# Sorting graph edges: three pieces of VectorE's work given to GpSimd and TensorE

## The diff under test

The rests of the turned rows and the sums of `land` run on GpSimd. GpSimd reads the turned rows from `xnT_f`, a new buffer of four tiles in SBUF that ScalarE fills by one more copy of each PSUM tile. GpSimd issues two scatters in each group, one group late, and the others after the last group. The two halves of a chunk number, before in two columns of PSUM that VectorE added, are accumulated by TensorE in one column with two matmuls. Some semaphores are merged, and `landed` is new.

```diff
-        part_w = sort_use("part_w_t", [128, PLACES], F32)
+        part_w = at("part_w_t", [128, 2, PLACES], F32, "work", 15872)
+        xnT_f = at("xnT_f_t", [128, 4, KD, NP], F32, "work", 16384)
...
+            def land(g):
+                in_chunks = lambda t: t.rearrange("p (j c) -> p j c", c=CHUNK)
+                pool.wait_ge(sort_ok, g + 1)
+                st.did(pool.tensor_tensor(part_w[:, g % 2], pieces[:, g % 2, 3], pieces[:, g % 2, 4], ALU.add))
+                st.did(pool.tensor_tensor(sort_sb[:, g, :, :, 0], in_chunks(pieces[:, g % 2, 0]), in_chunks(pieces[:, g % 2, 1]),
+                                          ALU.add))
+                st.join()
+                pool.tensor_tensor(sort_sb[:, g, :, :, 2], in_chunks(part_w[:, g % 2]), in_chunks(pieces[:, g % 2, 5]), ALU.add)\
+                    .then_inc(landed, 1)
+
+            def scatter(g, j):
+                pool.wait_ge(landed, g + 1)
+                pool.wait_ge(chunk_ok, g + 1)
+                pool.indirect_dma_start(
+                    out=sorted_edges, out_offset=bass.IndirectOffsetOnAxis(chunk_to[:, g, j:j + 1], 0),
+                    in_=sort_sb[:, g, j].rearrange("p c f -> p (c f)"), in_offset=None).then_inc(scattered, 16)
+
+            BESIDE = 2
             for g in range(GROUPS):
-                pool.wait_ge(sort_ok, g + 1)
-                pool.wait_ge(chunk_ok, g + 1)
-                for j in range(RUNS):
-                    pool.indirect_dma_start(...)
+                for t in TILES_OF[g]:
+                    pool.wait_ge(xnT_sb, t + 1)
+                    pool.tensor_tensor(xnT_lo[:, t, :, 0:NP], xnT_f[:, t % 4], xnT_hi[:, t, :, 0:NP].bitcast(F32),
+                                       ALU.subtract).then_inc(xnT_lo_ok, 1)
+                land(g)
+                for q in range(BESIDE * g - BESIDE, BESIDE * g):
+                    if q >= 0:
+                        scatter(q // RUNS, q % RUNS)
+            for q in range(BESIDE * GROUPS - BESIDE, GROUPS * RUNS):
+                scatter(q // RUNS, q % RUNS)
...
                 if t >= 2:
-                    pe.wait_ge(xnT_lo_ok, t - 1)
+                    pe.wait_ge(xnT_sb, t - 1)
...
                 for j in range(RUNS):
-                    m = pe.matmul(bank(4 + g % 2, 2, first=2 * j), reached[0:NB + 1, g % 2, j * 128:j * 128 + 128],
-                                  group_h[0:NB + 1, g, :], start=True, stop=True)
+                    for h in range(2):
+                        m = pe.matmul(bank(4 + g % 2, 1, first=j), reached[0:NB + 1, g % 2, j * 128:j * 128 + 128],
+                                      group_h[0:NB + 1, g, h:h + 1], start=(h == 0), stop=(h == 1))
...
-                after(act, chunk_ok, g - 1)
+                after(act, landed, g - 1)
...
                     act.wait_ge(xnT_ps, t + 1)
+                    if t >= 4:
+                        act.wait_ge(xnT_lo_ok, t - 3)
+                    A(xnT_f[:, t % 4].rearrange("p k n -> p (k n)"), bank(2 + t % 2, KD * NP), ACT.Copy)
                     A(xnT_hi[:, t, :, 0:NP], bank(2 + t % 2, KD * NP).rearrange("p (k n) -> p k n", k=KD), ACT.Copy)\
                         .then_inc(xnT_sb, 1)
...
-            def land(g):        # on VectorE: three sums of pieces, run_to, chunk_to
+            def chunk_places(g):
                 dve.wait_ge(chunk_ps, g + 1)
-                ends = bank(4 + g % 2, 2 * RUNS).rearrange("p (j h) -> p j h", h=2)
-                st.did(dve.tensor_tensor(run_to[:], ends[:, :, 0], run_row[:], ALU.add))
-                st.join()
-                dve.tensor_tensor(chunk_to[:, g], ends[:, :, 1], run_to[:], ALU.add).then_inc(chunk_ok, 1)
+                dve.tensor_tensor(chunk_to[:, g], bank(4 + g % 2, RUNS), run_row[:], ALU.add).then_inc(chunk_ok, 1)
...
-                for t in TILES_OF[g]:
-                    dve.wait_ge(xnT_sb, t + 1)
-                    dve.tensor_tensor(xnT_lo[:, t, :, 0:NP], bank(2 + t % 2, KD * NP).rearrange("p (k n) -> p k n", k=KD),
-                                      xnT_hi[:, t, :, 0:NP].bitcast(F32), ALU.subtract).then_inc(xnT_lo_ok, 1)
                 if g:
-                    land(g - 1)
-            land(GROUPS - 1)
+                    chunk_places(g - 1)
+            chunk_places(GROUPS - 1)
```

More of the change, by code:

```diff
@@ L333, in gps_layer @@
         run_row = s("run_row", [128, RUNS])
-        run_to = s("run_to", [128, RUNS])
         token = s("token", [128, TOPK * NB])
@@ L407, in gps_layer @@
             "reached_ok", "sort_in", "sort_ps", "sort_ok", "chunk_ps", "chunk_ok"))
-        scattered, table_ps = sem("scattered"), sem("table_ps")
+        scattered, landed, table_ps = sem("scattered"), sem("landed"), sem("table_ps")
         table_sb, side_out, xnT_lo_ok, w_hi_ok, w_lo_ok = (sem(n) for n in (
@@ L439, in gps_layer @@
             "var2_ok", "sd2_ok", "rstd2_ok", "xm_ok", "x2T_ps", "x2T_sb", "logit_ps"))
-        gap_ok, exp_ok, hotk_ok, route_ps, tile_ok = (sem(n) for n in (
-            "gap_ok", "exp_ok", "hotk_ok", "route_ps", "tile_ok"))
+        softmax_ok, hotk_ok, route_ps, tile_ok = (sem(n) for n in ("softmax_ok", "hotk_ok", "route_ps", "tile_ok"))
+        GAP_OK, EXP_OK = 1, 2
         logit_ok = sem("logit_ok")
@@ L585, in _ @@
             sp.wait_ge(chunk_ok, GROUPS)
-            sp.wait_ge(chunk_ps, GROUPS)
+            sp.wait_ge(landed, GROUPS)
             sp.wait_ge(zeros_out, 16)
@@ L726, in _ @@
             pool.wait_ge(zeros_out, 16)
-            for g in range(GROUPS):
-                pool.wait_ge(sort_ok, g + 1)
-                pool.wait_ge(chunk_ok, g + 1)
-                for j in range(RUNS):
-                    pool.indirect_dma_start(
-                        out=sorted_edges, out_offset=bass.IndirectOffsetOnAxis(chunk_to[:, g, j:j + 1], 0),
-                        in_=sort_sb[:, g, j].rearrange("p c f -> p (c f)"), in_offset=None).then_inc(scattered, 16)
+            def land(g):
[14 more added lines that the diff above has]
+            BESIDE = 2
+            for g in range(GROUPS):
+                for t in TILES_OF[g]:
[8 more added lines that the diff above has]
+                scatter(q // RUNS, q % RUNS)
             pool.wait_ge(table_sb, LOADS)
@@ L1424, in _ @@
                 copy_xm(t, t // 4 + 1)
-            act.wait_ge(gap_ok, 1)
-            A(wtmp[0:NP], wtmp[0:NP], ACT.Exp).then_inc(exp_ok, 1)
+            act.wait_ge(softmax_ok, GAP_OK)
+            A(wtmp[0:NP], wtmp[0:NP], ACT.Exp).then_inc(softmax_ok, 1)
             act.wait_ge(w2_in, 16 * NE)
@@ L1572, in _ @@
             step(dve.tensor_tensor(edge(place_h), by_col(place_i), by_col(place_j), ALU.add))
-            def land(g):
[L1575 to L1580, removed]
+            def chunk_places(g):
                 dve.wait_ge(chunk_ps, g + 1)
-                ends = bank(4 + g % 2, 2 * RUNS).rearrange("p (j h) -> p j h", h=2)
-                st.did(dve.tensor_tensor(run_to[:], ends[:, :, 0], run_row[:], ALU.add))
-                st.join()
-                dve.tensor_tensor(chunk_to[:, g], ends[:, :, 1], run_to[:], ALU.add).then_inc(chunk_ok, 1)
+                dve.tensor_tensor(chunk_to[:, g], bank(4 + g % 2, RUNS), run_row[:], ALU.add).then_inc(chunk_ok, 1)
             st.join()
@@ L1604, in _ @@
                     dve.tensor_tensor(res_shift[R], x_mean[R], rstd[R], ALU.mult).then_inc(scale_ok, 1)
-                for t in TILES_OF[g]:
-                    dve.wait_ge(xnT_sb, t + 1)
-                    dve.tensor_tensor(xnT_lo[:, t, :, 0:NP], bank(2 + t % 2, KD * NP).rearrange("p (k n) -> p k n", k=KD),
-                                      xnT_hi[:, t, :, 0:NP].bitcast(F32), ALU.subtract).then_inc(xnT_lo_ok, 1)
                 if g:
-                    land(g - 1)
-            land(GROUPS - 1)
+                    chunk_places(g - 1)
+            chunk_places(GROUPS - 1)
             dve.wait_ge(zeros_out, 16)
             dve.wait_ge(total_zero, 16)
+            dve.wait_ge(landed, GROUPS)
             heads = wkvT[:].rearrange("p k (h d) -> p (k h) d", d=HD)
@@ L1860, in _ @@
             st.join()
-            dve.tensor_tensor(wtmp[R], top_v[R, :, 1], top_v[R, :, 0], ALU.subtract).then_inc(gap_ok, 1)
+            dve.tensor_tensor(wtmp[R], top_v[R, :, 1], top_v[R, :, 0], ALU.subtract).then_inc(softmax_ok, 1)
             for k in range(TOPK):
@@ L1894, in _ @@
             st.did(dve.tensor_copy(slot_t[R], slot_q[R, 1]))
-            dve.wait_ge(exp_ok, 1)
+            dve.wait_ge(softmax_ok, EXP_OK)
             step(dve.tensor_scalar(wgt[R, 0, :], wtmp[R], 1.0, None, ALU.add))
```

## What the kernel has to compute

```python
xn = layernorm(x)                                # x: 3125 x 256, f32
hi, hj = xn[src], xn[dst]                        # 50000 edges
msg = silu(concat(hi, hj, edge_weight) @ mW1 + mb1)
msg = silu(layer_norm(msg, ln_g, ln_b) @ mW2 + mb2)
agg = segment_sum(msg, src, 3125)
y = silu(concat(xn, agg) @ uW1 + ub1) @ uW2 + ub2
x = x + xn + y + linear_attention(xn, Wqkv, Wout, bout)
x = x + top2_of_8_experts(layernorm(x), Wr, br, W1, b1, W2, b2)
```

## The kernel as it stood

| | |
|---|---|
| median of 3 runs | 1409.8 us (1403.49 to 1410.96) |
| the profiled execution | 1406.57 us, span 1404.8 us |
| busy over the span | TensorE 89%, VectorE 82%, ScalarE 64%, GpSimd 61% |
| sort stage, about 60 to 170 us | VectorE 12.72 of 13.53 us busy in two groups |
| scatters of the sort | 112, from 71.4 to 235.4 us |
| first use of the loaded table, by ScalarE | 288.0 us |
| ScalarE's copy of a turned tile (128x250) | 382 ns mean, 25 times |
| TensorE in the edge loop | 99% busy in nearly every slice from about 350 to 1100 us |

### One profiled run, no edit

One profiled execution on the slowest core, in us unless ns is written; L12 is line 12 of the kernel. 1 busy time (PEld: TensorE's weight loads), 2 busy tenths in 40 slices (PEclk: granted clock), 3 DMA queues, 4 the chain that ended last, 5 costly groups with the idle time before them and its releaser, 6 DMA issues.

```text
span 1404.8 us, 31979 instructions
## 1 busy us (share of the span) xinstructions
PE 1251.4 (89%) x8639; PEld 1124.4 (80%) x8640; DVE 1151.4 (82%) x2784; ACT 900.5 (64%) x1796; POOL 860.9 (61%) x960
## 2 busy tenths in 40 slices
PE   2688889988899999999999999999989857999990
PEld 1377778877899999999999999999976646888890
DVE  5999778843999999999999999999955787666662
ACT  0966444432778788878787887788844634666660
POOL 2178775033888888887788888887700115777761
PEclk7578899999999999999999999999999968999995
DMA  2931100022233333333333333333750163444448
GB/s 112 189 47 42 41 13 15 9 59 69 80 102 102 96 111 102 98 103 97 101 109 101 102 98 102 99 105 104 81 183 13 51 239 83 75 72 74 71 63 286
DMA packets 69786, 129.87 MB, mean 92 GB/s; under 512 B 22626, under 2 KB 43424, under 8 KB 69095
## 3 DMA queue, kind: packets, MB, share of 16 engines
q0 software_dynamic: 35408, 74.18, 22.6%
q1 hardware_dynamic: 33538, 51.70, 12.9%
q10 hardware_dynamic: 780, 3.24, 0.6%
HBM read 103.71 MB, written 25.22 MB: 92 GB/s over the span
## 4 chain that ended last, share of the span: by engine, by line
PE 77%; DVE 14%; DMA 4%; issue 2%; ACT 2%; DVEq 0%; ACTq 0%; SPq 0%; POOLq 0%
PE ps L1055 13%; PE ps L843 10%; PE ps L1033 7%; PE ps L1028 7%; PE ps L1045 7%; PE ps L1029 7%; DVE place_val_t L1598 2%; PE ps L1184 2%; PE ps L1213 2%; PE ps L1215 2%; PE ps L1214 2%; PE ps L1185 2%; PE ps L1186 2%; PE ps L909 2%; PE ps L1114 2%
## 5 line engine op out<-in xcount | busy, mean ns | idle before, releaser
L765 POOL DMA_INDIRECT msg_t<-dst_table,stage_idx x424 | 413.9, 976 | 119.9 <-issue 115.0
L1028 PE MATMUL ps<-w_hi_t,msg1T_hi_t 128*128 128x256 f32 x848 | 239.1, 304 | 0.0
L1348 ACT ACTIVATE msg1n_t<-msg_t,nw_b,nw_y 128x256 f32<-128x256 f32 x424 | 229.2, 589 | 0.0
L1029 PE MATMUL ps<-w_lo_t,msg1T_hi_t 128*128 128x256 f32 x848 | 221.8, 283 | 0.0
L1055 PE MATMUL ps<-msg_t,hot_t 128*125 128x256 f32 x848 | 218.3, 379 | 0.3 <-DVE hot_t L1759 0.3
L1336 ACT ACTIVATE msg1T_hi_t<-ps 128x512 fp32r<-128x512 f32 x212 | 126.8, 598 | 127.4 <-PE ps L843 125.5
L1732 DVE TENSOR_TENSOR agg_t<-agg_t,ps 125x256 f32 x424 | 172.9, 408 | 23.8 <-issue 19.2
L1033 PE MATMUL ps<-w_hi_t,msg1T_lo_t 128*128 128x256 f32 x848 | 171.3, 284 | 0.0
L1029 PEld LDWEIGHTS ps<-w_lo_t,msg1T_hi_t 128*128 128x128 f32 x848 | 163.3, 193 | 0.0
L1028 PEld LDWEIGHTS ps<-w_hi_t,msg1T_hi_t 128*128 128x128 f32 x848 | 162.0, 191 | 0.0
L1055 PEld LDWEIGHTS ps<-msg_t,hot_t 128*125 128x125 f32 x848 | 144.1, 187 | 14.1 <-issue 1.0
(11 more groups left out here) (373 smaller groups left out, 3062.7 us busy)
## 6 DMA issues: line engine op xcount, KB each, us to landing
near_rows<-row_list SPq DMA_DIRECT2D x42, 320.0 KB
w_sb_t<-in_L_ffn_W_dram SPq DMA_DIRECT2D x16, 512.0 KB, 8.5
msg_t<-dst_table,stage_idx POOLq DMA_INDIRECT x424, 2.8
res_t<-in_x_dram SPq DMA_DIRECT2D x1, 3125.0 KB
total<-zero_chunks_t SPq DMA_DIRECT2D x1, 3125.0 KB, 30.8
dst_table<-dst_stage SPq DMA_DIRECT2D x25, 125.0 KB
xm_table<-xm_t POOLq DMA_DIRECT2D x5, 625.0 KB, 7.6
sum_a_t<-total SPq DMA_DIRECT2D x5, 625.0 KB, 10.7
```

The lines of the kernel that those rows point to most:

```text
L765: pool.indirect_dma_start(out=msg1[:, k, j, :], out_offset=None, in_=dst_table, in_offset=bass.IndirectOffsetOnAxis(stage_idx[:, G * k + j ...
L1028: pe.matmul(o[j], part(msg1T_hi, j, c), w2_hi[:, c, :], start=(c == 0), stop=False)
L1029: pe.matmul(o[j], part(msg1T_hi, j, c), w2_lo[:, c, :], start=False, stop=False)
L1348: m = A(msg1n[:, (kl + 1) % 2, j, :], msg1[:, kk, j, :], ACT.Identity, bias=nw_b[:, kk, j:j + 1], scale=nw_y[:, kk, j:j + 1])
```

## Forecast, written ahead of the run

VectorE was taken to bound the sort; relieved, the round would fall from 6.76 to 6.0 us, set by three nearly equal engines. Thirteen groups at 0.75 us gain 10 us, giving 1400 us, range 1390 to 1410.

## Timing with the edit

Slower: a run takes 0.67% more time than it did.

The changed kernel takes 1416.85 us (1408.53 to 1418.86), against 1406.42 us of the kernel before in the same runs: a ratio of 1.0067, 95% interval 1.0046 to 1.0089. It is slower, by about 10 us. The profiled executions have spans of 1417.1 and 1404.8 us.

What follows compares the result with a forecast made beforehand.

Steps and rivals of the forecast that it cites:

- GpSimd gets two rests, about 0.7 us each, and three small sums, 0.6 us ... which fits: GpSimd in the sort: this added arithmetic plus two scatters of 1.26 us makes 4.5 us a group, within the round.
- slack that is nearly used, but holds: Sorted table: scatters end near 263 us, its load follows near 265, and it is wanted at about 278.
- So the round falls to 6.0 us: Sort stage: the round falls from 6.76 us to the slowest of three nearly equal engines plus some waiting, 6.0 us.
- Seven more tiny matmuls add about 0.3 us: TensorE in the sort: its full-speed round of about 5.1 us grows to 5.4 us.
- two plain copies, 0.7 us: ScalarE in the sort: the added copies raise its busy time from 4.5 to 5.2 us a round.
- All on the chain: Sort stage: thirteen groups gain 0.75 us each, 10 us, and all of it shortens the whole time.
- The way to the other side: GpSimd arithmetic stretched beside VectorE: rests of 1.5 us, round 7.7 us, time 1422 us; slower given 0.09.

## Afterwards

### Why the prediction was wrong

The prediction was 1400 us, within 1390 to 1410, a gain of 10 us; the measured time is 1416.85 us, a loss of 10 us.

**The main cause is that GpSimd's queue became the path to the sorted table.** The changed kernel issues its last scatter at 283.6 us instead of 234.4 us. The table's load follows at 285.8 us and lands at 300.9 us, when TensorE has been idle for 4.5 us; its first product with the table starts 10.6 us later than before, and the edge loop behind it 11.4 us later, of the 12.3 us by which the whole execution grew. It is GpSimd's added work that does this: with only the sums given back to VectorE the last scatter came 14.5 us earlier and the kernel took 1403.6 us; with only the rests given back it came 17.3 us earlier and the kernel took 1400.9 us.

The same queue is late in a second way, inside the rounds of the sort, which put off the products in front of the table by 5.8 us. With eight scatters left out, TensorE did not wait for the table, and the edge loop still began 7.2 us later than before (1415.8 us in all). So the table's path is the later of two that both grew. Two kernels show that shortening the rounds does not help while the queue ends late. With the rests merely put ahead of the scatters in GpSimd's queue, the rounds of the sort were 0.8 us shorter than before and the products in front of the table ended 7.6 us earlier; TensorE then waited 8.5 us for the table, the edge loop began 1.5 us later than before, and the kernel took 1410.7 us against 1404.6. (The other 4.6 us of that loss arose behind that point, and their cause is open.) With no scatters beside the sort the rounds were as short (5.97 us), the table came at 320.9 us, and the kernel took 1438.0 us.

- **The step that failed: "GpSimd gets two rests, about 0.7 us each, and three small sums, 0.6 us ... which fits", and "slack that is nearly used, but holds".** That made 13 x 1.4 + 16 x 0.6 = 28 us of arithmetic for the whole sort; it was 57.1 us. GpSimd's round, forecast at 4.5 us, held 6.4 us of busy time (52.46 us of 60 in the sort, at 7.27 us a round), and 0.6 of the other 0.9 us were the pauses ahead of its two scatters. The price was taken from one 128x1024 subtraction by its size, and that price is nearly right when VectorE is quiet. Beside VectorE's large comparison a sum took up to eight times as long. The last scatter was forecast near 263 us and started at 283.6: the scatters behind the sort began at 173.9 us instead of about 160, there were 84 of them instead of 82, and each took 1.32 us with its pause instead of 1.26. The slack failed as well, and by the forecast's own times: from 265 to 278 us it left the table's load 13 us, and put nothing in for the load itself, which takes 15.1 us.

How a GpSimd operation is stretched shows in the timeline of the changed kernel, first beside VectorE's large comparison and then, at the end of the sort, alone:

```profile
115.75 2.24 DVE L1611 TENSOR_TENSOR lane_hot_e_t<-pair_iota_t,edge_h_t 125x3328 bf16<-125x3328 bf16 x1
...
116.20 1.88 POOL L731 TENSOR_TENSOR part_w_t<-pieces_t 128x28 f32<-128x28 f32 x1
...
118.05 0.53 POOL L732 TENSOR_TENSOR sort_sb_t<-pieces_t 128x28 f32<-128x28 f32 x1
...
121.34 2.91 DVE L1611 TENSOR_TENSOR lane_hot_e_t<-pair_iota_t,edge_h_t 125x3328 bf16<-125x3328 bf16 x1
...
121.76 2.98 POOL L749 TENSOR_TENSOR xnT_lo_t<-xnT_f_t,xnT_hi_t 128x250 fp32r<-128x250 f32 x2
...
167.76 0.24 POOL L731 TENSOR_TENSOR part_w_t<-pieces_t 128x28 f32<-128x28 f32 x1 [0.86 <-ACT sort_sb_t L1301]
167.96 0.25 POOL L732 TENSOR_TENSOR sort_sb_t<-pieces_t 128x28 f32<-128x28 f32 x1
```

A sum of 28 columns takes 0.24 us alone and 1.88 us when it starts inside VectorE's comparison: it ends at 118.08 us, just behind the comparison's end at 117.99 us. VectorE pays too: the comparison takes 1.89 us in the mean before and 2.24 and 2.91 us in these rows, both of which begin while a GpSimd instruction is still under way. The Trainium skill, "SBUF — State Buffer", section "Who interferes with whom", states that a VectorE instruction with two SBUF inputs contends with a GpSimd instruction that reads SBUF. The trace agrees: 0.24 against 1.88 us. The same section calls the contention an exclusive lock, in which the order of issue decides who is blocked. The first pair, whose ends are 0.09 us apart, agrees with that.

- **"So the round falls to 6.0 us": wrong for the change as made, right for its parts.** It rose, from 6.86 to 7.27 us, though VectorE was relieved. GpSimd makes the rests only behind two scatters, and TensorE waited 11.4 us for them in nine rounds, where before it had waited 9.5 us, for VectorE's products. At 101.7 us, when TensorE had just waited 1.92 us and was in a wait of 1.00 us, the granted clock fell; it was 0.51 over the next 6.9 us, and a sort product took 3.59 instead of 2.06 us. But the mean granted clock of the sort was hardly lower than before (0.87 and 0.88), so the lower clock is nothing that the change brought in; what is new is the wait for the rests. With the rests ahead of the scatters the round was 6.03 us; with the rests back on VectorE 5.96 us; with the sums back on VectorE 6.40 us. So a round of 6.0 us was to be had, but not in this order. The time of a run also goes with its clock: three of the changed kernel's thirteen timed runs, with a mean granted clock of 0.946 to 0.948, took 1408.5 to 1411.9 us, and the ten with 0.937 to 0.941 took 1416.0 to 1418.9 us. At what point of the program these runs differed is not on record.
- **"Seven more tiny matmuls add about 0.3 us", "two plain copies, 0.7 us": not what set the rounds.** The kernel with the sums back on VectorE keeps both and has rounds of 6.40 us, shorter than before.
- **"All on the chain": wrong past the first few microseconds.** With the rests back on VectorE the products before the table ended 11.5 us earlier than before, and the time fell by only 3.4 us (1400.9 against 1404.33), with TensorE waiting 5.5 us for the table and the edge loop beginning 5.4 us earlier. The table becomes the end of this stage as soon as the sort gains.
- **The way to the other side was the right one in kind.** The prediction gave 9% to a slower kernel by stretched GpSimd arithmetic, at 1422 us, in which the rounds would grow by 0.9 us. They grew by 0.4 us, and the late table, which it did not count there, was the later path. One scatter stretched to 1.98 us in the profile of the kernel before was the sign that deserved more than 9%.

Left open: what the 4.5 us of waiting for the table are worth at the end. With eight scatters left out TensorE had the table 5.3 us earlier and no wait, and the edge loop began 4.2 us earlier, but the time, 1415.78 us, was not clearly lower. The waits around which the clock fell were seen, but no run held the clock up with the same waits.

### What to carry to other kernels

Price work for GpSimd by what it costs beside the VectorE instructions that will run with it, and not by a quiet operation scaled by size: here 28 us became 57. When an engine's queue also issues transfers that a later stage needs, add up the whole queue to its last transfer and then the load behind it; room in each round is not enough. And put what another engine waits for ahead of what nobody waits for yet: that order alone was worth 1.2 us a round here, though the whole kernel kept only 6 us of it, as the queue's end came next.

### What the runs showed of the hardware that was not expected

- Two rests of 128x250 on GpSimd took 1.30 us beside a quiet VectorE and up to 2.99 us beside its comparison of 125x3328. With no scatters beside the sort, a single rest took 1.60 us in the mean between 90 and 150 us.
- Short waits of TensorE did not always cost clock. With the sums back on VectorE it waited 9.6 us in nine pieces, up to 1.8 us each, between 90 and 150 us, and the granted clock stayed at 1.00. In the changed kernel the clock fell to 0.51 around two waits of 1.92 and 1.00 us that lay within 4.2 us. Before, waits of up to 2.0 us in every second round went with a mean of 0.88.
- The 636 KB load of the table took 15.1 us, about 43 GB/s from its issue to its use. From 286 to 300 us the mean busy share of the 16 DMA engines was 0.13, about what two of them busy all the time would make. The kernel before showed the same: 46 GB/s at a share of 0.12 from 237 to 251 us, so the price that the forecast left out could be read there.
- Issuing a scatter is stretched too: 0.96 us on a quiet GpSimd, and 2.45 us with the sums back on VectorE when it started inside the comparison.
